# Scan layer: convolution through tap-scaled weights, one-step silu, and batch-by-batch order

**Profiler page.** One profiled execution on the slowest core, in us unless ns is written; L12 is line 12 of the kernel. 1 busy time (PEld: TensorE's weight loads), 2 busy tenths in 40 slices (PEclk: granted clock), 3 DMA queues, 4 the chain that ended last, 5 costly groups with the idle time before them and its releaser, 6 DMA issues.

```text
span 167.3 us, 2756 instructions
## 1 busy us (share of the span) xinstructions
PE 134.7 (81%) x965; PEld 83.4 (50%) x965; DVE 105.8 (63%) x266; ACT 74.4 (44%) x292; POOL 57.6 (34%) x70
## 2 busy tenths in 40 slices
PE   6969698986799898699885859999949779995413
PEld 2634444664264656599843325454436537672112
DVE  0679985357997363997260797878761044477692
ACT  3065999215699651224105168676663004100301
POOL 8800756210275419999111033333370010001000
PEclk9999999999999998589999999999987999999555
DMA  4999970000000000000000000000000000000001
GB/s 170 347 419 412 423 261 2 0 0 0 0 4 0 2 4 0 0 0 4 4 0 0 0 4 0 0 4 0 0 0 4 6 2 0 0 0 0 4 0 31
DMA packets 3227, 8.81 MB, mean 53 GB/s; under 512 B 357, under 2 KB 1545, under 8 KB 2954
## 3 DMA queue, kind: packets, MB, share of 16 engines
q1 hardware_dynamic: 3066, 8.25, 12.8%
q10 hardware_dynamic: 144, 0.35, 0.6%
HBM read 8.47 MB, written 0.13 MB: 51 GB/s over the span
## 4 chain that ended last, share of the span: by engine, by line
PE 52%; DVE 26%; POOL 7%; ACT 5%; issue 4%; DMA 2%; POOLq 0%; SPq 0%; DVEq 0%
PE S L929 29%; PE T L978 8%; POOL PR L304 6%; DVE PR L536 6%; PE T L929 5%; DVE MX L532 4%; DMA first<-in_first 2%; PE O L995 2%; DVE MX L530 2%; PE D L995 2%; PE D L929 2%; PE O L929 1%; ACT QZ L352 1%; DVE xn L518 1%; ACT xnT L386 1%
## 5 line engine op out<-in xcount | busy, mean ns | idle before, releaser
L304 POOL TENSOR_TENSOR PR<-PR,RSUM 128x512 f32<-128x512 f32 x24 | 29.0, 1209 | 49.9 <-DVE RSUM L551 49.9
L362 ACT ACTIVATE PR<-PR 128x128 f32<-128x128 f32 (+1 forms) x96 | 31.8, 336 | 11.3 <-DVE PR L536 11.2
L978 PE MATMUL T<-const,PR 128*128 128x128 f32 x128 | 20.1, 293 | 8.4 <-POOL PR L304 8.4
L978 PEld LDWEIGHTS T<-const,PR 128*128 128x128 f32 x128 | 14.8, 147 | 18.8 <-POOL PR L304 16.7
L371 ACT ACTIVATE PT<-T 128x512 f32<-128x512 f32 x32 | 18.2, 591 | 10.4 <-PE T L978 10.4
L536 DVE TENSOR_TENSOR PR<-S,MX 128x512 f32<-128x512 f32 (+1 forms) x24 | 20.9, 869 | 0.8
L929 PE MATMUL S<-onesb 128*128 128x512 bf16 x70 | 18.3, 406 | 1.3 <-POOL onesb L282 1.3
L362 ACT ACTIVATION_READ_ACCUMULATOR PR<-PR 128x1 f32 x96 | 18.3, 191 | 0.0
L929 PE MATMUL S<-KBx,QZ 128*128 128x512 f32 x32 | 16.3, 592 | 0.0
L929 PE MATMUL S<-KB,QZ 128*128 128x512 f32 x32 | 16.3, 592 | 0.0
L532 DVE TENSOR_REDUCE MX<-S 128x4 f32<-128x1024 f32 x8 | 9.8, 1222 | 8.5 <-PE S L929 8.5
(11 more groups left out here) (235 smaller groups left out, 225.7 us busy)
## 6 DMA issues: line engine op xcount, KB each, us to landing
w<-in_w SPq DMA_DIRECT2D x4, 512.0 KB, 7.7
w<-in_w SPq DMA_DIRECT2D x2, 1024.0 KB, 11.4
scanw<-in_scanw SPq DMA_DIRECT2D x1, 906.0 KB, 14.0
ffn<-in_ffn SPq DMA_DIRECT2D x1, 768.0 KB, 15.4
selfw<-in_selfw SPq DMA_DIRECT2D x1, 576.0 KB, 5.3
cross<-in_cross SPq DMA_DIRECT2D x1, 448.0 KB, 6.4
const<-in_const ACTq DMA_DIRECT2D x1, 345.5 KB, 3.3
first<-in_first SPq DMA_DIRECT2D x1, 321.0 KB, 4.0
```

What stands on the lines that cost most here:

```text
L304: e.tensor_tensor(t, t, RSUM[:, i, :].unsqueeze(2).to_broadcast([P, J, P]), ALU.mult)\
L362: last = e.activation(t, t, ACT.Exp, accum_out=SUM[:, i, j:j + 1])
L978: last = e.transpose(T[:, u % 2, j * P:(j + 1) * P], PR[:, i % 4, s * J + j, :], ident)
```

**Timings so far.**

| | before |
|---|---|
| median of 3 runs | 169.61 us (169.49 to 174.69) |
| span of the profiled execution | 167.3 us |
| PE, busy share of the span | 134.7 us, 81% |
| DVE, busy share | 105.8 us, 63% |
| ACT, busy share | 74.4 us, 44% |
| POOL, busy share | 57.6 us, 34% |

**Computes.**

```python
def _L1_attn_ref(x, W_in, b_in, conv_w, conv_b, W_bc, b_bc, log_decay, W_out, b_out):
    ug = x @ W_in + b_in                     # 128 -> 512
    u, gate = jnp.split(ug, 2, axis=-1)      # 256 channels each
    u_t = jnp.transpose(u, (0, 2, 1))
    u_conv = lax.conv_general_dilated(u_t, conv_w, window_strides=(1,), padding=[(d_conv - 1, 0)],
                 dimension_numbers=('NCH', 'OIH', 'NCH'), feature_group_count=d_inner)   # 4 causal taps
    u_conv = jax.nn.silu(jnp.transpose(u_conv + conv_b[None, :, None], (0, 2, 1)))
    b, c = jnp.split(u_conv @ W_bc + b_bc, 2, axis=-1)
    a = jnp.exp(-jax.nn.softplus(log_decay))
    # state = state * a + b_t;  y_t = state * c_t, over the tokens
    y = y * jax.nn.sigmoid(gate)
    return y @ W_out + b_out

x = x + _L1_attn_ref(_layernorm(x), ...)
x = x + _L1_ffn_ref(_layernorm(x), ...)
```

**Patch.**

- The convolution is folded into the input projection: on POOL, W_in's u half is multiplied by each of the four taps (`wtap`), and the normalised, transposed x goes into a padded tile `xpad`, of which four shifted windows are multiplied, per batch and channel tile, into one accumulating PSUM region.
- The biases (b_in through the taps, with the edge of the padding, and conv_b) come from a five-row matmul `edgew` x `since`, issued before the warm-up matmuls; the biases of the gate and of b and c are one-row matmuls.
- silu is one `ACT.Silu` out of PSUM; a `Silu` of one column stands ahead of the stage.
- The scan reads PSUM directly. Each batch has one scan over both channel tiles (256 columns).
- The norms on both sides go batch by batch. The counts of warm-up matmuls in `WARM` stay; the group `E_conv` is no longer issued.

Core of the diff:

```diff
+SCAN, SCAN_W = columns(win=4 * P, ld=2, wout=2 * P, wbc=8 * P, tap=8 * P)
+EDGE, EDGE_W = columns(row=2 * P, tap=2 * P, since=P)
...
             e.wait_ge(sem("late_in"), 32)
-            e.tensor_scalar(bgh[:, :], part(scanw, SCAN, "bin")[:, 2:4], 0.5, None, ALU.mult).then_inc(sem("scan_const"), 1)
-            e.tensor_scalar(bbc2[:, :], part(scanw, SCAN, "bbc")[:, 2:4], 2.0, None, ALU.mult).then_inc(sem("scan_const"), 1)
+            e.wait_ge(sem("edge_in"), 16)
             for k in range(4):
-                e.tensor_scalar(taps[:, k, :], ident, part(scanw, SCAN, "cw")[:, 4 + k:5 + k], None, ALU.mult)\
+                e.tensor_tensor(wtap[:, k, :], part(scanw, SCAN, "win")[:, 0:2 * P], wtap[:, k, :], ALU.mult)\
                     .then_inc(sem("scan_const"), 1)
+            e.tensor_tensor(edgew[:, :], part(edge, EDGE, "row"), part(edge, EDGE, "tap"), ALU.mult)\
+                .then_inc(sem("scan_const"), 1)
 
...
             for ct in range(2):
-                for b in range(B):
-                    e.tensor_copy(decay[:, ct, b, 1:P],
-                                  avec[:, 2 + ct:3 + ct].to_broadcast([P, P - 1])).then_inc(sem("decay"), 1)
+                e.tensor_copy(decay[:, ct, 1:P],
+                              avec[:, 2 + ct:3 + ct].to_broadcast([P, P - 1])).then_inc(sem("decay"), 1)
             power(3)
             softmax("D_")
-            power_both(4)
-            power_both(5)
+            power(4)
+            power(5)
 
...
-            for b in range(B):
-                xn_transposed(4, b)
-
-            for k, ct in enumerate((1, 0)):
-                e.wait_ge(sem("E_u"), k + 1)
-                e.activation(upad[:, ct, :, 3:P + 3], S[:, ct, 0:B * P].rearrange("p (b t) -> p b t", b=B),
-                             ACT.Identity, bias=part(scanw, SCAN, "bin")[:, ct:ct + 1]).then_inc(sem("E_up"), 1)
-            e.wait_ge(sem("scan_const"), 1)
-            for ct in range(2):
-                e.wait_ge(sem("E_g"), ct + 1)
-                e.activation(thg[:, ct, :], S[:, 2 + ct, 0:B * P], ACT.Tanh, scale=0.5,
-                             bias=bgh[:, ct:ct + 1]).then_inc(sem("E_thg"), 1)
-            e.wait_ge(sem("E_convp"), 1)
-            e.activation(th[:, 1, :], T[:, 0, 0:B * P], ACT.Tanh, scale=0.5).then_inc(sem("E_th"), 1)
-            e.wait_ge(sem("E_conv"), 1)
-            e.activation(th[:, 0, :], conv[:, :, :].rearrange("p b t -> p (b t)"), ACT.Tanh,
-                         scale=0.5).then_inc(sem("E_th"), 1)
+            e.activation(warmed[:, :], ones[:, 0:1], ACT.Silu)
+            for b in range(B):
+                e.wait_ge(sem("xn_t"), B * 4 + b + 1)
+                e.activation(xpad[:, b, 3:P + 3], T[:, b, 0:P], ACT.Copy).then_inc(sem("xnT"), 1)
+            for b in range(B):
+                e.wait_ge(sem("E_conv"), b + 1)
+                e.activation(su[:, b, :, :].rearrange("p c t -> p (c t)"), S[:, 2 + b, 0:2 * P], ACT.Silu)\
+                    .then_inc(sem("E_su"), 1)
+                e.wait_ge(sem("E_g"), b + 1)
+                e.activation(thg[:, b, :], (O, D)[b][:, 0:2 * P], ACT.Tanh, scale=0.5).then_inc(sem("E_thg"), 1)
...
-            both_batches("D_", 4)
-
-
-            cw, cb = part(scanw, SCAN, "cw"), part(scanw, SCAN, "cb")
-
-            e.wait_ge(sem("E_up"), 2)
-            link(e.tensor_scalar(conv[:, :, :], upad[:, 0, :, 3:P + 3], cw[:, 3:4], cb[:, 0:1], ALU.mult, ALU.add))
-            for k in range(3):
-                ins = e.scalar_tensor_tensor(conv[:, :, :], upad[:, 0, :, k:k + P], cw[:, k:k + 1], conv[:, :, :],
-                                             ALU.mult, ALU.add)
-                if k < 2:
-                    link(ins)
-                else:
-                    ins.then_inc(sem("E_conv"), 1)
-            convs = (T[:, 0, 0:B * P], conv[:, :, :].rearrange("p b t -> p (b t)"))
-            for k, ct in enumerate((1, 0)):
-                e.wait_ge(sem("E_th"), k + 1)
-                e.scalar_tensor_tensor(su[:, ct, :], th[:, ct, :], 1.0, convs[k], ALU.add, ALU.mult).then_inc(sem("E_su"), 1)
-            e.wait_ge(sem("decay"), 4)
-            e.wait_ge(sem("E_thg"), 2)
-            e.wait_ge(sem("scan_const"), 2)
-            bbc = part(scanw, SCAN, "bbc")
-
-            def b_of(ct):
-                e.wait_ge(sem("E_b"), ct + 1)
-                return step(e.tensor_scalar(bT[:, ct, :], T[:, ct, 0:B * P], 0.5, bbc[:, ct:ct + 1], ALU.mult, ALU.add))
-
-            def scan(ct, ready):
-                e.wait_ge(sem("dve_step"), ready)
-                return step(e.tensor_tensor_scan(st[:, ct, :], decay[:, ct, :, :].rearrange("p b t -> p (b t)"),
-                                                 bT[:, ct, :], 0.0, ALU.mult, ALU.add))
-
-            def gate(ct, ready):
-                e.wait_ge(sem("dve_step"), ready)
-                return step(e.scalar_tensor_tensor(thg[:, ct, :], thg[:, ct, :], 1.0, st[:, ct, :], ALU.add, ALU.mult))
-
-            def output(ct, ready):
-                e.wait_ge(sem("dve_step"), ready)
-                e.wait_ge(sem("E_c"), ct + 1)
-                e.scalar_tensor_tensor(gated[:, ct, :], (O, D)[ct][:, 0:B * P], bbc2[:, ct:ct + 1], thg[:, ct, :], ALU.add,
-                                       ALU.mult).then_inc(sem("E_y"), 1)
-
-
-            scanned0 = scan(0, b_of(0))
-            b_ready1 = b_of(1)
-            gated0 = gate(0, scanned0)
-            scanned1 = scan(1, b_ready1)
-            output(0, gated0)
-            output(1, gate(1, scanned1))
-
-            both_batches("E_", 5, 0.25)
+            first_batch("D_")
+            second_batch("D_", 4)
+
+            e.wait_ge(sem("decay"), 2)
+
+            def scanned(b):
+
+                e.wait_ge(sem("E_b"), b + 1)
+                done = step(e.tensor_tensor_scan(st[:, b, :], decay[:, :, :].rearrange("p c t -> p (c t)"),
+                                                 T[:, b, 0:2 * P], 0.0, ALU.mult, ALU.add))
+                e.wait_ge(sem("E_thg"), b + 1)
+                e.wait_ge(sem("E_c"), b + 1)
+                link(e.scalar_tensor_tensor(cg[:, b, :], thg[:, b, :], 1.0, S[:, b, 0:2 * P], ALU.add, ALU.mult))
+                e.wait_ge(sem("dve_step"), done)
+                e.tensor_tensor(gated[:, b, :, :].rearrange("p c t -> p (c t)"), st[:, b, :], cg[:, b, :], ALU.mult)\
+                    .then_inc(sem("E_y"), 1)
+
+            def scan_residual(b):
+
+                e.wait_ge(sem("E_out"), b + 1)
+                link(e.scalar_tensor_tensor(X[:, b, :], S[:, 2 + b, 0:P], 0.5, X[:, b, :], ALU.mult, ALU.add))
+                moments(b)
+
+            scanned(0)
+            scanned(1)
+            scan_residual(0)
+            scan_residual(1)
+            for b in range(B):
+                normalise(5, b)
...
-            keep_warm("D_norm")
-
-
+
+            e.wait_ge(sem("scan_const"), 5)
+            for b in range(B):
+                for ct in range(2):
+                    mm(S[:, 2 + b, ct * P:(ct + 1) * P], tile(edgew, ct), part(edge, EDGE, "since"),
+                       start=(ct == 0), stop=False)
+            bg, bbc = part(rows, ROWS, "bg"), part(rows, ROWS, "bbc")
+            for b in range(B):
+                for ct in range(2):
+                    mm((O, D)[b][:, ct * P:(ct + 1) * P], tile(bg, ct), ones[0:1, :], start=(ct == 0), stop=False)
+            keep_warm("D_norm", T[:, 1, :])
+            win, wbc, wout = part(scanw, SCAN, "win"), part(scanw, SCAN, "wbc"), part(scanw, SCAN, "wout")
             for b in range(B):
                 norm_t(4, b)
-            e.wait_ge(sem("xnT"), 5 * B)
-            win = part(scanw, SCAN, "win")
-            for ct in (1, 0, 2, 3):
-                mm(S[:, ct, 0:B * P], tile(win, ct), xnT[:, :]).then_inc(sem("E_u" if ct < 2 else "E_g"), 1)
-
-            e.wait_ge(sem("scan_const"), 6)
-            for b in range(B):
-                mm(T[:, 0, b * P:(b + 1) * P], part(rows, ROWS, "cb"), ones[0:1, :], start=(b == 0), stop=False)
-            e.wait_ge(sem("E_up"), 1)
-            for k in range(4):
-                last = mm(T[:, 0, 0:B * P].rearrange("p (b t) -> p b t", b=B), taps[:, k, :], upad[:, 1, :, k:k + P],
-                          start=False, stop=(k == 3))
-            last.then_inc(sem("E_convp"), 1)
-            keep_warm("E_conv", D)
-            wbc = part(scanw, SCAN, "wbc")
-            for ct in range(2):
-                e.wait_ge(sem("E_su"), 2)
+                e.wait_ge(sem("xnT"), 4 * B + b + 1)
+                for ct in range(2):
+                    for k in range(4):
+                        last = mm(S[:, 2 + b, ct * P:(ct + 1) * P], wtap[:, k, ct * P:(ct + 1) * P], xpad[:, b, k:k + P],
+                                  start=False, stop=(k == 3))
+                last.then_inc(sem("E_conv"), 1)
+                for ct in range(2):
+                    last = mm((O, D)[b][:, ct * P:(ct + 1) * P], tile(win, 2 + ct), xpad[:, b, 3:P + 3], start=False)
+                last.then_inc(sem("E_g"), 1)
+
```

(104 more changed lines are left out.)

**Effect.** The kernel now needs 1.7% more time.

The changed kernel takes 172.68 us (median of four runs, 171.45 to 176.06) against 169.59 us before: the ratio is 1.017, with a 95% interval of 1.009 to 1.025. The runs of a kernel spread by several microseconds, the longer ones with a lower mean granted clock of the tensor engine (176.06 us at 0.922, 171.45 us at 0.946), so a ratio here compares only the runs that this disturbed least, and the stages are compared in profiles, between stretches of equal clock.

The account below looks back on a forecast made before the run. The tensor engine was taken to set the pace: 1.3 us later transpose, plus 3.6 us longer layer, minus 1.0 us norm gives 3.9 us; 169.6 + 3.9 - 0.8 (FFN clock) = 172.7 us, range 170.4 to 174.8 us.

Parts of the forecast that it names:

- the tensor engine bounds the stage: Around the change: waits run mostly through fp32 matmuls, and the removed vector steps mostly ran beside matmuls; no separate size.
- the first transpose would start 1.3 us later: Ahead of the scan layer: eight bias matmuls (2.6 us) and the warm-up delay the transpose from 137.25 us by 1.3 us.
- the layer would take 15.3 us where it took 11.7 us: First projection to residual: convolution 4.3, gate 1.1, states 6.9, output 1.7, copies and second transpose 1.3 us; 3.6 us added.
- The convolution was dear by my price: Convolution in the scan layer: 16 products of 128 columns, forecast at 4.3 us.
- the second transpose with its copy: Within the scan layer: the copies and a second transpose together were forecast at about 1.3 us.
- The products of b and c with their biases: The states in the scan layer: 16 products with 8 biases, forecast at 6.9 us.
- batch 1's shorter norm: Norm term of the sum: batch 1's shorter norm returns about 1.0 us.
- the FFN would run its first matmuls at the full clock: FFN start: the tensor engine idles less beforehand, so its first matmuls may run at full clock, giving back about 0.8 us.
- The way to a time that is not slower: Bias matmuls cost half and full clock lasts deep into the FFN: 2.6 us and another 1 us off, about 169.2 us.
- the table load: Rival in a follow-up without the early Silu: table loads cost on the path, 1.3 us or more; no chance given.
- the batch-by-batch norms: Rival in a follow-up, both sides of the scan layer: the norms' order causes the slowdown, 1 to 3 us; no chance given.
- folding the convolution: Rival in the 256-column follow-up: folding the convolution is itself the loss, time 170 us or more; no chance given.

**Why the prediction was right.**

The outcome was 1.7% slower, and the forecast 172.7 us stood beside 172.68 us measured. The main cause is the sixteen small bias matmuls that the change puts on the tensor engine, which sets the pace of the whole stage (from the last projection's products to the transposes before the FFN). With the eight ahead of the warm-up left out, the stage took 2.09 us less. With the eight for b and c left out, the stretch from the second gate's matmuls to the last residual took 3.33 us less. Added, without having been tried together, that is 5.4 us, more than the 2.8 us that the stage lost (24.04 us against 21.22 us); if the two do add, the rest of the change gains about 2.6 us. The traces agree: the products of b and c and their biases took 6.81 us, where the same products without biases had taken 3.55 us, and that alone is as much as the whole layer lost from its first product to its last residual (3.22 us).

That the forecast met the median to 0.02 us is luck. Its net change was 3.1 us, and the two profiles differ by 2.6 us; the runs of the changed kernel spread over 4.6 us, and in other series the kernel before had medians of 171.2 to 172.6 us. The mechanism was right; two costs in the sum were too high by 0.9 us together, and two gains by 0.35 us together, and these partly cancelled:

- That the tensor engine bounds the stage, and that the vector engine's removed steps therefore pay little: right. The engine was busy 14.58 of the 14.95 us from the first convolution product to the last residual. The one-step silu, put alone into the kernel before, gave 0.5 us.
- That the first transpose would start 1.3 us later, behind the bias and warm-up matmuls: nearly, 138.39 us against 137.25 us, 1.14 us. The eight matmuls cost 1.98 us and not 2.6 us, and 0.31 us of the delay was already there at the last projection's products. (By the forecast's own rows the warm-up would have ended at 138.7 us rather than 138.5 us.) The layer's first product came only 0.82 us later, since it waits for batch 0's transpose alone. So 1.3 us was too much by 0.5 us.
- That the layer would take 15.3 us where it took 11.7 us: 14.95 us, 3.2 us more instead of 3.6 us. But the terms were sized on the wrong basis. I priced a 128-column product at 0.27 us (the rows I named give 0.25 us to the next start, or 0.29 us as a quarter of 1.16 us) and a one-row bias matmul at 0.32 us, as if each had a price of its own. In fact both take 0.22 us among their like, and each passage from 128 rows to one and back costs about 0.39 us. The convolution was dear by my price (4.3 us forecast; its two groups of eight products took 1.88 and 1.89 us), the second transpose with its copy took 0.64 us where copies and transpose had 1.3 us, and the output took 2.2 us, with two warm-ups of 0.5 us ahead of it, where the sum had 1.7 us. The products of b and c with their biases came out right (6.9 us forecast, 6.81 us) only because in the rows that I had read a bias stood beside the products, as it does there. Issued together instead of in pairs, the same bias matmuls took 1.15 us less; given 128 rows, of which 127 are zero, 1.45 us less. Neither brought the stage back to its old length: it took 22.88 us and 22.48 us, because the sixteen matmuls themselves are still there.
- That batch 1's shorter norm gives back 1.0 us: right, 0.91 us: 2.07 us from the last residual (153.98 us) to the end of the norm (156.05 us) against 2.98 us.
- That the FFN would run its first matmuls at the full clock: right. The FFN took 9.77 us against 10.31 us, 0.54 us less where I said 0.8 us.
- The way to a time that is not slower, that the biases cost half of the 5.1 us at which I had them and that the full clock lasts deep into the FFN: the biases cost all of it (5.4 us, as far as the two parts add), and the FFN gave back 0.54 us and not 1.8 us.
- Rivals that fell: the table load (in the changed kernel it lay in the scalar engine's idle time at 129.01 us, ahead of the stage; without the early Silu it ran beside the second convolution and the stage took 24.03 us); the batch-by-batch norms (alone in the kernel before: ratio 0.985, interval 0.965 to 1.005); folding the convolution (kept in the 256-column form, with the biases of the gate and of c in operands and fewer warm-ups, the stage took 19.27 us at full clock, 1.95 us under the kernel before, of which the two warm-ups left out before the output are about 0.5 us). Splitting each product into two of half the width cost nothing by itself: two of 128 columns take 0.45 us and one of 256 takes 0.45 us when nothing with another number of rows stands between.

What stays open: the 0.31 us before the stage, whether the two savings add, and how much of the clock's falls a form of the kernel brings on itself. The whole times of most of the runs with parts taken away do not show what their profiles show.

**What to carry to other kernels.**

Where the tensor engine sets the pace, a bias added by a matmul is not free: put it into an operand of the activation or of the vector operation that reads the result anyway. If it must be a matmul, issue all of them together or give them the same number of rows as their neighbours, and not in pairs between full products; here that saved 1.2 to 1.5 us of the 3.3 us that eight of them cost. A matmul's price read from a row holds only beside the same neighbours. When engines alternate, count first what the change puts on the engine whose queue is full, and only then what it takes off the others.

**What the runs showed of the hardware.**

A change between 128 rows and one in fp32 matmuls costs time. Two one-row matmuls took 0.44 us among one-row matmuls and 0.64 us between products of 128 rows; the four products after them took 1.08 us instead of 0.89 us. With all rows at 128 both extras were gone. Between five rows and one no extra shows: the pair of one-row matmuls behind the five-row ones took 0.44 us as well. The Trainium skill, page "TensorEngine Tiling (Array Packing)", section "Tiling Modes", says that changing the tiling mode drains the engine. These traces agree, with about 0.2 us for each way, if a one-row matmul runs in another mode than one of 128 rows, which they can't show directly.

Silu and tanh needed no table change between them: in every kernel that used both there was one load of 1.28 us ahead of the first Silu and none after it.

In the scan layer and ahead of it the granted clock fell from 1.00 to 0.50 for spells of 3 to 10 us, at places that differed between executions, also inside stretches where the engine was busy without a gap (139.0 to 142.5 us in the changed kernel without its warm-up, busy 3.50 of 3.50 us). The eight products of a batch's convolution, 2.05 us at the full clock, took 3.27 us in such a spell. In one series on one chip the kernel before took 168.5 to 168.8 us with a mean clock of 0.94 or more, and 170.5 to 174.3 us with 0.925 or less. That spread is larger than the effect of the change, so a change of 1 to 2% in such a kernel is read from stretches of equal clock. In the one profile without the warm-up ahead of the first transpose, a fall of the clock took back what leaving it out had saved.
